# Stack copies and reciprocals moved to GpSimd, and the end and the prologue of an attention and expert layer reordered

### What is the reference?

```python
def _L0_attn_ref(x, qkv_w, qkv_b, proj_w, proj_b):      # B, N, DIM = 4, 1024, 128; 16 heads of 8
    qkv = x @ qkv_w.T + qkv_b
    ...
    q = q * cos + _rotate_half(q) * sin
    k = k * cos + _rotate_half(k) * sin
    attn = jax.nn.softmax(jnp.einsum('abhqd,abhkd->abhqk', q, k) * hd ** -0.5, axis=-1)
    out = jnp.einsum('abhqk,bhkd->abhqd', attn, v)
    ...
    return out @ proj_w.T + proj_b

def _L0_ffn_ref(x, gate_w, expert_w):                    # 8 experts
    chosen = jnp.argmax(jnp.einsum('bsh,eh->bse', x, gate_w), axis=-1)
    onehot = jax.nn.one_hot(chosen, gate_w.shape[0], dtype=x.dtype)
    expert_out = jnp.einsum('bsh,efh->bsef', x, expert_w)
    return x + jnp.einsum('bsef,bse->bsf', expert_out, onehot)

x = x + _L0_attn_ref(_layernorm(x), ...)
x = x + _L0_ffn_ref(_layernorm(x), ...)
```

### What was edited?

Six things are altered. The stack copies of batches 1 to 3 are issued by GpSimd instead of SP, for batches 2 and 3 one in two turns from turn 33 of the batch before on (was one in each turn from turn 76 on), with a semaphore for each batch and the first half of q ahead of k. The reciprocals of quads 0 to 14 become a power with exponent -1 on GpSimd. The statistics of the next batch are taken tile by tile. The last quad but one takes the way of the last: all eight experts' products with its tokens, and a sum weighted by the chosen expert on VectorE, in two parts between the steps of the last quad, in place of masking, eight expert products and GpSimd's sum; the last quad's products go to the single banks, too. In the prologue the biases are loaded by ACT's queue and come first, the second table's first half comes after the token transposes, and the high part of q is copied ahead of the late k.

```diff
-    turns = {"load": (-90,), "stats": (-72, -70, -68, -66), ..., "stack": (76,)}
+    turns = {"load": (-104,), "stats": (-97, -95, -91, -89, -85, -81, -75, -73, -65), ..., "stack": (33,)}
...
+D_EXPERTS = (L_STAGE + 1, L_PROJ)
+D_SUMS = (L_INVERT, L_Z)
+D_STORE = L_GATES
...
-        LOAD_ORDER = [(qk, half, j, r) for qk, half in ((1, 0), (0, 0), (0, 1)) for j in range(PAIR) for r in range(len(Q_PARTS))]
+        LOAD_ORDER = [(qk, half, j, r) for qk, half in ((0, 0), (1, 0), (0, 1)) for j in range(PAIR) for r in range(len(Q_PARTS))]
...
@@ sync
-                        if b and at == 0:
-                            sp.wait_ge(s_lo, 4 * b)
-                            sp.wait_ge(s_sfree, S_AT["scores", (b - 1) * BATCH_TURNS - 1 if b > 1 else QUAD_TURNS - 1] + 1)
-                        load_stack(sp, b, at)
...
@@ gpsimd
+                g = quad_due(t, Q_INVERT)
+                if g is not None:
+                    pool.wait_ge(t_den, 16 * (g + 1))
+                    need(pool, t_rdst, 16 * (g - 1))
+                    nc.gpsimd.tensor_tensor(rden[:, g % 2, :], den[:, g % 2, :], mone[0:QH * GROUPS_C, 0:1].broadcast_to((QH * GROUPS_C, BLOCK)), ALU.pow).then_inc(t_rd, 1)
...
+                for b in range(1, B):
+                    every = 2 if b > 1 else 1
+                    at = due(t, turn_of("stack", b), every, LOADS)
+                    if at is not None:
+                        if at == EACH:
+                            pool.wait_ge(s_lo, 4 * b)
+                        if at == 0:
+                            pool.wait_ge(s_lo, 4 * b - 3)
+                            pool.wait_ge(s_sfree, S_AT["scores", (b - 1) * BATCH_TURNS - 1 if b > 1 else QUAD_TURNS - 1] + 1)
+                        load_stack(nc.gpsimd, b, at)
...
@@ scalar
             high_first(0, 1)
+            high_first(1, 0)
             late_k()
-            high_first(1, 0)
...
@@ vector
+            def tile_statistics(b, n):
+                if n == 0:
+                    dve.wait_ge(s_x, 32 * b)
+                    dve.wait_ge(s_mv, b * TPB)
+                    dve.wait_ge(s_xn, 2 * b)
+                if n < TPB:
+                    nc.vector.bn_stats(bn6[:, n, :], x_sb[:, n, :]).then_inc(s_bn, 1)
+                if n > 0:
+                    dve.wait_ge(s_bn, b * TPB + n)
+                    nc.vector.bn_aggr(mv[:, n - 1, :], bn6[:, n - 1, :]).then_inc(s_mv, 1)
...
+            def choose_experts(g, part):
+                par, done = g % 2, 2 * (E - 2) * (g - LAST + 1) + (E - 2) * part
+                over = [filled_with("all experts", g, part, u) for u in range(2)]
...
+                for n in range(E):
+                    i, u = divmod(n, 2)
+                    e = part * E // 2 + i
...
+                    ins = nc.vector.scalar_tensor_tensor(x1[:, par, u, :], over[u][:, i * D:(i + 1) * D], hit[:, par, u, e:e + 1], x1[:, par, u, :], ALU.mult, ALU.add)
...
-                g = LAST if t == L_INVERT else quad_due(t, Q_INVERT)
-                if g is not None:
-                    dve.wait_ge(t_den, 16 * (g + 1))
-                    need(dve, t_rdst, 16 * (g - 1))
-                    nc.vector.reciprocal(rden[:, g % 2, :], den[:, g % 2, :]).then_inc(t_rd, 1)
+                if t == L_INVERT:
+                    dve.wait_ge(t_den, 16 * (LAST + 1))
+                    dve.wait_ge(t_rdst, 16 * (LAST - 1))
+                    nc.vector.reciprocal(rden[:, LAST % 2, :], den[:, LAST % 2, :]).then_inc(t_rd, 1)
...
@@ tensor
+            table_half(0, 0)
+            tokens_t(0, 0, UT)
+            tokens_t(0, 1, UT)
+            table_half(1, 0)
...
+            def all_experts(g, part):
+                for u in range(2):
+                    mm(fill_m("all experts", g, part, u)[:, :], z_t[:, g % 2, u * P:(u + 1) * P],
+                       ew_t[:, part * E // 2:(part + 1) * E // 2, :].rearrange("p e d -> p (e d)"), start=True, stop=True).then_inc(s_mfull, 1)
...
+                if t == D_EXPERTS[1]:
+                    all_experts(LAST - 1, 1)
...
+                if t == D_EXPERTS[0]:
+                    all_experts(LAST - 1, 0)
                 if t == L_GATES:
...
+                    for part in range(2):
+                        all_experts(LAST, part)
```

More of the change, by code:

```diff
@@ L66 @@
 L_ZT, L_GATES, L_CHOOSE, L_STORE = (L_STAGE + n for n in range(7, 11))
-E_LATE = (L_SPREAD, L_SPREAD, L_PROJ, L_STATS, L_ROOT, L_Z, L_GATES, L_GATES)
-Y_LATE, STORE_LATE = L_STAGE + 11, L_STAGE + 12
+D_EXPERTS = (L_STAGE + 1, L_PROJ)
+D_SUMS = (L_INVERT, L_Z)
+D_STORE = L_GATES
 END = L_STAGE + 13
 def turn_of(work, b, n=0):
-    turns = {"load": (-90,), "stats": (-72, -70, -68, -66), "root": (-63,), "xn": (-57, -45), "xt": (-51, -39, -5, -3),
-             "qk": (-37, -35, -19, -7, 13, 25, 27, 29), "turned": (-34, -6, 26, 30), "rope": (-31, 1, 33, 43), "split": (-13, 7, 39, 51), "v": (45, 57, 59, 61), "stack": (76,)}
-    early = {("load", 0): 0, ("stats", 0): 4, ("stats", 1): 5, ("stats", 2): 7, ("stats", 3): 8, ("root", 0): 17, ("xn", 0): 18, ("xn", 1): 21,
+    turns = {"load": (-104,), "stats": (-97, -95, -91, -89, -85, -81, -75, -73, -65), "root": (-63,), "xn": (-57, -45), "xt": (-51, -39, -5, -3),
+             "qk": (-37, -35, -19, -7, 13, 25, 27, 29), "turned": (-34, -6, 26, 30), "rope": (-31, 1, 33, 43), "split": (-13, 7, 39, 51), "v": (45, 57, 59, 61), "stack": (33,)}
+    early = {("load", 0): 0, **{("stats", n): (4, 4, 5, 5, 7, 7, 8, 8, 9)[n] for n in range(TPB + 1)}, ("root", 0): 17, ("xn", 0): 18, ("xn", 1): 21,
              ("xt", 0): 23, ("xt", 1): 25, ("xt", 2): 29, ("xt", 3): 31, ("qk", 0): 27, ("qk", 1): 33, ("qk", 2): 37, ("qk", 3): 39, ("qk", 4): 47, ("qk", 5): 49,
              ("qk", 6): 53, ("qk", 7): 55, ("turned", 0): 34, ("turned", 1): 40, ("turned", 2): 50, ("turned", 3): 56, ("rope", 0): 37, ("split", 0): 41, ("rope", 1): 45,
-             ("split", 1): 48, ("rope", 2): 53, ("split", 2): 56, ("rope", 3): 60, ("split", 3): 64, ("v", 0): 57, ("v", 1): 59, ("v", 2): 61, ("v", 3): 63}
+             ("split", 1): 48, ("rope", 2): 53, ("split", 2): 56, ("rope", 3): 60, ("split", 3): 64, ("v", 0): 57, ("v", 1): 59, ("v", 2): 61, ("v", 3): 63, ("stack", 0): 76}
     if b == 1 and (work, n) in early:
@@ L87, in due, with quad_due @@
     return n if left == 0 and 0 <= n < count else None
[L90 to L94, removed]
+def quad_due(t, at, quads=LAST):
+    return due(t, at, QUAD_TURNS, quads)
 def score_ring():
+    yield "biases",
     yield "weights",
-    for n in range(2):
-        yield "table", n, 0
+    yield "table", 0, 0
     yield "xt", 0, 0
     yield "xt", 0, 1
-    yield "biases",
+    yield "table", 1, 0
     yield "late qk", 1
@@ L143, in score_ring @@
         for n in range(2 * PIECES):
-            g = quad_due(t, Q_EXPERTS[n], E_LATE[n])
+            g = quad_due(t, Q_EXPERTS[n], LAST - 1)
             if g is not None:
@@ L148, in score_ring @@
             yield "zt", LAST
-        if t == L_GATES:
-            for u in range(2):
-                yield "all experts", u
         if 0 <= t - LAG < UNITS:
@@ L176, in max_ring @@
             yield "proj",
+        if t in D_EXPERTS:
+            for u in range(2):
+                yield "all experts", LAST - 1, D_EXPERTS.index(t), u
         if t == L_GATES:
             yield "gates", LAST
+            for part in range(2):
+                for u in range(2):
+                    yield "all experts", LAST, part, u
 def max_unit(t):
@@ L227, in layer_kernel @@
         mhalf = sb("mhalf", [P, 1])
+        mone = sb("mone", [P, 1])
         sign = sb("sign", [P, 1])
@@ L303, in layer_kernel @@
         s_prod, s_rope, s_hi, s_res, s_mid, s_lo = sem("rotary_products"), sem("rope_made"), sem("high_part"), sem("first_residue"), sem("middle_part"), sem("low_part")
-        s_stack, s_stack0 = [sem("stack_loaded_even"), sem("stack_loaded_odd")], sem("first_stack_late_q_loaded")
+        s_stack, s_stack0 = [sem(f"stack_loaded_{b}") for b in range(B)], sem("first_stack_late_q_loaded")
         s_turned = [sem("q_turned"), sem("k_turned")]
@@ L335, in load_x0 @@
                 eng.dma_start(x_sb[c * BLOCK:(c + 1) * BLOCK, f * UT:(f + 1) * UT, :], x[0].rearrange("(r t c) d -> c r t d", r=BLOCK, c=2)[c, :, f * UT:(f + 1) * UT, :]).then_inc(s_x0[f], 16)
-        LOAD_ORDER = [(qk, half, j, r) for qk, half in ((1, 0), (0, 0), (0, 1)) for j in range(PAIR) for r in range(len(Q_PARTS))]
+        LOAD_ORDER = [(qk, half, j, r) for qk, half in ((0, 0), (1, 0), (0, 1)) for j in range(PAIR) for r in range(len(Q_PARTS))]
         EACH = PAIR * len(Q_PARTS)
         EARLY = EACH + EACH // 2
-        FIRST_ORDER = LOAD_ORDER[EACH:2 * EACH] + LOAD_ORDER[:EACH] + LOAD_ORDER[2 * EACH:]
         def load_stack(eng, b, n):
-            qk, half, j, r = LOAD_ORDER[n] if b else FIRST_ORDER[n]
+            qk, half, j, r = LOAD_ORDER[n]
             heads, rows = slice(j * ROW_TILE, (j + 1) * ROW_TILE), slice(j * ROW_TILE + r * HD, j * ROW_TILE + (r + 1) * HD)
             if qk:
```

(142 more changed lines are left out.)

### What does the profiler show before the change?

The page is one execution under the profiler, slowest core; times in us unless marked ns, Lnnn a source line. Parts: engine busy times, 40 slices in busy tenths (PEclk is TensorE's granted clock), DMA queues, the critical chain, the costliest instruction groups (busy, mean ns, idle before and its releaser), DMA issues.

```text
span 810.7 us, 14619 instructions
## 1 busy us (share of the span) xinstructions
PE 766.0 (94%) x4994; PEld 266.8 (33%) x4996; DVE 695.5 (86%) x1322; ACT 598.4 (74%) x809; POOL 388.6 (48%) x531
## 2 busy tenths in 40 slices
PE   6889999999999999989999999989999999999975
PEld 3222232233333333333333333323233333233334
DVE  3788999989999999988999999999999999999203
ACT  2425888777887878777887878777887878888861
POOL 6343485354735764454654861332525242424352
PEclk9865999999999999999999999999999999999997
DMA  4234312442202113442202013443101010101110
GB/s 113 39 45 58 74 32 48 68 93 35 63 1 74 35 39 55 70 86 36 68 1 60 23 32 58 69 82 35 52 1 54 2 50 8 36 22 28 35 41 13
DMA packets 49624, 37.18 MB, mean 46 GB/s; under 512 B 20632, under 2 KB 42912, under 8 KB 49552
## 3 DMA queue, kind: packets, MB, share of 16 engines
q1 hardware_dynamic: 48634, 35.77, 22.3%
q10 hardware_dynamic: 918, 0.49, 0.2%
HBM read 15.16 MB, written 2.40 MB: 22 GB/s over the span
## 4 chain that ended last, share of the span: by engine, by line
PE 81%; DVE 8%; issue 4%; ACT 3%; DMA 2%; POOL 1%; SPq 0%; ACTq 0%; DVEq 0%; POOLq 0%
PE ps_o L1224 27%; PE ps_m L1084 19%; PE ps_s L1100 15%; PE ps_s L1188 8%; DVE mx L966 6%; ACT prob L837 3%; PE ps_s L1162 2%; PE ps_s L1171 1%; PE ps_m L1232 1%; PE ps_s L1004 1%; PE ps_s L996 1%; POOL zm L668 1%; PE ps_m L1033 1%; DMA den<-o_sb 1%; PE ps_s L1178 1%
## 5 line engine op out<-in xcount | busy, mean ns | idle before, releaser
L966 DVE TENSOR_REDUCE mx<-ps_m 128x1 f32<-128x512 f32 x1024 | 636.8, 682 | 47.8 <-PE ps_m L1084 46.9
L837 ACT ACTIVATE prob<-ps_s 128x1024 f32<-128x1024 f32 x512 | 496.3, 1021 | 24.7 <-PE ps_s L1100 17.2
L1224 PE MATMUL ps_o<-prob,v_ring 128*32 128x512 f32 x2048 | 274.5, 608 | 0.1
L1084 PE MATMUL ps_m<-k_st,q_st 48*128 48x512 bf16 x1024 | 229.0, 392 | 16.4 <-DVE mx L966 15.2
L1100 PE MATMUL ps_s<-q_st,k_st 51*128 51x512 bf16 x1024 | 199.8, 386 | 7.2 <-DMA q_st<-ms_t 3.2
L1084 PEld LDWEIGHTS ps_m<-k_st,q_st 48*128 48x128 bf16 x1024 | 70.4, 93 | 291.0 <-DVE mx L966 238.8
L668 POOL TENSOR_TENSOR zm<-z_t,oh_bc 128x1024 f32<-128x1024 f32 x30 | 86.7, 2923 | 18.1 <-PE ps_s L1100 13.7
L823 ACT ACTIVATE e_sb<-ps_s 128x128 f32<-128x128 f32 x120 | 33.3, 277 | 81.8 <-PE ps_s L1188 80.6
L1188 PE MATMUL ps_s<-ew_t,zm 128*128 128x128 f32 x480 | 87.0, 307 | 5.1 <-POOL zm L668 5.1
L676 POOL TENSOR_TENSOR x<-x,e_sb 128x256 f32<-128x256 f32 x45 | 32.7, 727 | 113.6 <-ACT e_sb L823 111.2
L1100 PEld LDWEIGHTS ps_s<-q_st,k_st 51*128 51x128 bf16 x1024 | 50.2, 93 | 84.2 <-ACT prob L837 16.1
(11 more groups left out here) (131 smaller groups left out, 473.2 us busy)
## 6 DMA issues: line engine op xcount, KB each, us to landing
oh_bc<-max_rows SPq DMA_DIRECT2D x15, 512.0 KB, 3.8
q_st<-split_sb SPq DMA_DIRECT2D x96, 64.0 KB
k_st<-split_sb SPq DMA_DIRECT2D x48, 128.0 KB
rc<-rc SPq DMA_DIRECT2D x48, 64.0 KB, 2.0
xres<-in_L_attn_x SPq DMA_DIRECT2D x32, 64.0 KB, 2.4
out<-x SPq DMA_DIRECT2D x31, 64.0 KB, 2.1
a_raw<-o_sb SPq DMA_DIRECT2D x60, 32.0 KB
a_rden<-rden_t SPq DMA_DIRECT2D x15, 128.0 KB
```

Source lines behind the costliest of these rows:

```text
L837: nc.scalar.activation(prob[:, s % SLOTS, :, :].rearrange("p a q -> p (a q)"), src[:, :], ACT.Exp, scale=SCALE).then_inc(s_sfree, 1)
L966: nc.vector.tensor_reduce(mx[:, hq % 2, j, a, tile, half_k:half_k + 1], src[:, :], AX.X, ALU.max).then_inc(s_mfree, 1)
L1084: mm(to[:, :], q_st[rows, par, half, 2 * hg + a, tile * P:(tile + 1) * P], k_st[rows, par, 2 * hg + a, half_k * HALF:(half_k + 1) * HALF], ...
L1224: ins = mm(ps_o[i * CG:(i + 1) * CG, :], v_ring[:, g % 2, tile, i, :], prob[:, (v + i // 2) % SLOTS, i % 2, :], start=tile == 0, stop=tile ...
```

### How long did it take before?

| | before |
|---|---|
| median of three runs | 810.83 us (810.57 to 816.68) |
| profiled execution: its own time, its span | 812.59 us, 810.7 us |
| granted TensorE clock, mean | 0.969 |
| busy: PE, DVE, ACT, POOL | 766.0, 695.5, 598.4, 388.6 us |
| share of the chain that ended last: PE, DVE, ACT | 81%, 8%, 3% |

### What did the forecast say?

TensorE and in-order GpSimd were taken to share the limit: 811 - 12 gains + 75 power stalls + 10 copies = 884 us, lowered to 872 for stalls hidden in existing waits; 8 times in 10 between 800 and 910 us.

### Faster or slower?

Run time went up by 13.3%.

The changed kernel takes 921.66 us (median of four runs, 920.49 to 922.13) beside 811.75 us before on the same chip: a ratio of 1.133, 95% interval 1.1295 to 1.1365. The profiled execution has a span of 920.2 us, with a mean granted TensorE clock of 0.917.

The account below looks back on a forecast made before the run.

Parts of the forecast that it names:

- Cost of one power: On GpSimd, the power over the 64 columns of an inverse: 0.157 us a column over 0.41, an estimated 10.4 us, 15 times.
- Slack ahead of the split: GpSimd's 1.33 us idle plus about 3.5 us until TensorE needs the rows; some 5 us of each power stalls TensorE: 75 us.
- Stalls hidden in waits that exist already: Part of TensorE's stalls falls into waits already there, which lowers the sum from 884 to 872 us.
- Copies on GpSimd: About 33 of 108 stack copies, 0.66 us each on SP, fall between masking and split: 0 to 30 us added, 10 taken.
- The relief of SP is worth little: Taking the 108 stack copies, 0.66 us each, off SP's queue was said to gain little; no size given.
- Gains of 12 us: Time taken away: VectorE's reciprocals 4 us, TensorE's expert products at the end 5, prologue's earlier transposes and q copy 3.
- VectorE's relief of 15 reciprocals: In the steady part VectorE loses 15 reciprocals of 0.55 us, 8 us in all, of which 4 were credited.

### Why the forecast had the direction right and the size too small

The forecast was 872 us, 800 to 910; the kernel took 921.7 us. The mechanism, a power on GpSimd that holds up the split of the maxima, was the right one. What failed is the sum: several of its terms were mis-sized, all to the same side, and the largest, the slow clock behind each stop of TensorE, was put at nothing and took 24.4 us.

**The main cause.** It is the reciprocal's move to GpSimd: a power of 10.55 us in front of the split of the maxima, in an engine that works in order. With the 15 reciprocals alone put back on VectorE, the changed kernel takes 812.4 us instead of 921.7, the same as before the change (ratio 0.998, interval 0.9957 to 1.0008). In the trace TensorE waits 92.1 us for that split, in 15 places, one for each power; before, it never waited there.

**Cost of one power: right.** It was extended from powers of 2 and of 8 columns in the trace of before (0.72 and 1.66 us) to 10.4 us at 64; it measured 10.55 us, and 5.45 us at 32 columns. The price goes by columns, 0.16 us each.

**Slack ahead of the split: right, but rounded to the low side in the sum.** 1.33 us of idle time in one window and some 3.5 us of lead were taken as free. A power of 10.4 us exceeds these 4.83 us by 5.6 us, 84 us in 15 times; the sum took 5 us, 75 in all. With the stack copies put back on SP and the power kept, one run, TensorE waited 79.7 us for the split, 5.3 us for each power, so 5.2 us were free. With the copies on GpSimd as well, the wait is 92.1 us: they take 12.4 us of that slack, and 4.4 us for each power are left. A run in which GpSimd raised only half of the columns to the power gives 4.3 us.

**What a stop costs behind itself: left out.** This is the largest missing term. The sum counted only the time in which TensorE stands. Behind a stop of 4.5 us the granted clock averaged 0.57 for four us, where full speed is 1.00, a mixture of the levels of 1.2 and 2.4 GHz, and the same eight products took 1.94 us in place of 1.06. Over the whole kernel TensorE's busy time grew from 766.0 to 790.4 us, by 24.4 us, with fewer matmuls than before (4972 for 4994); with the reciprocals alone put back on VectorE it is 764.5 us, and the granted clock from 100 to 780 us is 1.00 in place of 0.93. The difference of the spans (920.2 - 810.7 = 109.5 us) is that 24.4 and 85.1 us more of idle time: 92.1 from the split, less some 7 us of other idle time that went. The Trainium skill says in "TensorE: Matmul & The Clock Gate", Part 1, that an array left idle drops to half rate and has to be kept busy before it runs at full rate again. The trace agrees: 1.00 ahead of the stop, 0.57 behind it, then 1.00.

**Stalls hidden in waits that exist already: counted too high.** The sum of 884 us was lowered to 872 on this ground, by 12 us. TensorE's idle time other than the wait for the split is 920.2 - 790.4 - 92.1 = 37.7 us, and 809.4 - 764.5 = 44.9 us with the reciprocals back on VectorE, so some 7 us were hidden. The wait for the transfers of the maxima's rows is one that went (4.1 us with the reciprocals back). The largest, that of the max matmuls for VectorE, did not shrink: 16.1 us after, 15.2 before.

**Copies on GpSimd: right in kind, and a little dearer.** An issue on GpSimd takes 0.59 us, near the 0.66 us that SP takes, and 10 us were counted. With the copies alone put back on SP and the power kept, the kernel took 908.0 us in one run, so they cost some 14 us. They did so because the power had used up the slack already: without the power, the kernel with the copies on GpSimd is no slower than before (ratio 0.998).

**"The relief of SP is worth little": right beside the power, wrong without it.** With the power kept and the copies back on SP, TensorE waited only 0.7 us for the rows of maxima that SP sends in the same queue. With the power gone, the kernel that issues the copies from SP, at the turns of the changed kernel, takes 830.9 us and the one that issues them from GpSimd 812.4 us. In the first TensorE waits 22.5 us for these rows, in the second 4.1 us.

**Gains of 12 us: hardly there.** The kernel with only the reciprocals put back is at 0.998 of before, and the interval holds no gain for certain. In the prologue the token transposes do start earlier (10.93 us, before 12.43), but the second table's products now stand between them and the projections, and the first max matmul starts at 29.87 us, before at 29.95. At the end 3.1 us were won and 5 counted: from the last product with the values to the end of the span 23.3 us, before 26.4. VectorE's relief of 15 reciprocals did not shorten TensorE's waits for its maxima (16.1 us after, 15.2 before).

What stays open: how the loss of clock splits over the 15 stops, and whether the power could be placed behind the split without making the inverse late for SP's queue; the latter wasn't tried.

### What carries over to other kernels?

Before work is moved to an engine with much idle time, look at what stands behind it in that engine's order, and at the time until the next engine needs that: an engine busy 48% of the span had some 5 us free at this place, and 15 pieces of 10.55 us moved to it cost 109 us, where each had kept the other engine for 0.55 us. Price a stop of TensorE with the slow clock behind it; here a further 24 us on 92. And one run with a piece of half the size tells slack from proportional cost.

### What did the runs show that was not expected?

The price of GpSimd's power goes by columns without a bend from 2 to 64 (0.72 us at 2, 1.66 at 8, 5.45 at 32, 10.55 at 64, the last two on 64 partitions), against 0.54 us for VectorE's reciprocal of the same 64x64. A copy between SBUF tiles issued by GpSimd holds that engine for 0.59 us, and SP's issue of one takes 0.61 to 0.66 us. With the 108 copies on GpSimd and the reciprocals on VectorE the kernel took 812.4 us, and before the change 813.6 us on the same chip: where GpSimd has slack, such issues cost nothing that could be measured.
